# Attention in one core's kernel: GpSimd adds the exponentials of two of four key tiles, the product with ones runs over three; cosines go to VectorE, the rounded part to ScalarE

**Trace summary.** One profiled execution on the slowest core, in us unless ns is written; L12 is line 12 of the kernel. 1 busy time (PEld: TensorE's weight loads), 2 busy tenths in 40 slices (PEclk: granted clock), 3 DMA queues, 4 the chain that ended last, 5 costly groups with the idle time before them and its releaser, 6 DMA issues. The chain is left out here.

```text
span 2521.6 us, 37031 instructions
## 1 busy us (share of the span) xinstructions
PE 2158.0 (86%) x13484; PEld 1468.0 (58%) x13484; DVE 1413.8 (56%) x2130; ACT 983.6 (39%) x1819; POOL 1013.5 (40%) x684
## 2 busy tenths in 40 slices
PE   1984869999976999987969989989999958995898
PEld 1874754444375444433448768768778745764676
DVE  3443446777535677742434444444454458995995
ACT  1220004555500455542335435445355324532551
POOL 2220034776203476722313323223233236872893
PEclk9997878999987899998979999999999988998899
DMA  5563940111094011107442432332432329745781
GB/s 184 195 207 113 234 133 22 51 39 39 18 233 129 22 51 39 43 18 261 160 170 90 148 121 100 137 138 84 153 138 100 122 64 234 204 120 144 215 227 61
DMA packets 144745, 312.80 MB, mean 124 GB/s; under 512 B 21691, under 2 KB 35771, under 8 KB 136379
## 3 DMA queue, kind: packets, MB, share of 16 engines
q1 hardware_dynamic: 116442, 267.95, 34.5%
q10 hardware_dynamic: 28160, 43.00, 5.3%
HBM read 226.31 MB, written 71.99 MB: 118 GB/s over the span
## 5 line engine op out<-in xcount | busy, mean ns | idle before, releaser
L866 DVE TENSOR_REDUCE at_nm<-at_ps_a 128x1 f32<-128x512 f32 x512 | 326.3, 679 | 178.2 <-PE at_ps_a L720 178.2
L1279 DVE TENSOR_TENSOR ml_f_low<-ml_f,ml_f_high 128x512 fp32r<-128x512 f32 x128 | 177.1, 1384 | 398.3 <-ACT ml_f_high L1254 398.3
L1328 POOL TENSOR_TENSOR ml_ht_low<-ml_hf,ml_ht_high 128x512 fp32r<-128x512 f32 x128 | 166.1, 1298 | 553.9 <-ACT ml_hf L1251 553.9
L810 ACT ACTIVATE at_pt<-at_ps_c 128x512 f32<-128x512 f32 x512 | 278.0, 595 | 231.3 <-PE at_ps_c L737 231.3
L1250 ACT ACTIVATE ml_ht_high<-ml_ps_h,ml_b1t 128x512 fp32r<-128x512 f32 x128 | 88.3, 690 | 385.9 <-PE ml_ps_h L1189 319.2
L1200 PE MATMUL ml_ps_o<-ml_f_high,ml_ht_high 128*128 128x512 f32 x512 | 202.5, 396 | 38.6 <-DVE ml_f_low L1279 29.2
L561 PE MATMUL cv_ps_pc<-at_taps,cv_z 128*128 128x96 f32 x1248 | 155.0, 284 | 64.6 <-DMA cv_z<-z_scratch 63.4
L1189 PE MATMUL ml_ps_h<-ml_xt_high,ml_f_high 128*128 128x512 f32 x512 | 203.1, 397 | 3.4 <-DVE ml_xt_low L1289 3.4
L1200 PE MATMUL ml_ps_o<-ml_f_high,ml_ht_low 128*128 128x512 f32 x512 | 201.0, 393 | 0.0
L1200 PE MATMUL ml_ps_o<-ml_f_low,ml_ht_high 128*128 128x512 f32 x512 | 200.8, 392 | 0.0
L1189 PE MATMUL ml_ps_h<-ml_xt_high,ml_f_low 128*128 128x512 f32 x512 | 200.2, 391 | 0.0
(11 more groups left out here) (220 smaller groups left out, 5380.4 us busy)
## 6 DMA issues: line engine op xcount, KB each, us to landing
ml_f<-in_L_conv_fc_weight SPq DMA_DIRECT2D x64, 1024.0 KB, 4.9
cv_z<-z_scratch SPq DMA_DIRECT2D x104, 384.0 KB, 7.8
z_scratch<-pj_z SPq DMA_DIRECT2D x64, 384.0 KB, 2.3
at_ts<-at_q SPq DMA_DIRECT2D x64, 256.0 KB, 2.5
sa_xw<-x SPq DMA_DIRECT2D x36, 256.0 KB, 5.1
sb_xw<-x SPq DMA_DIRECT2D x36, 256.0 KB, 4.6
pj_x<-in_x SPq DMA_DIRECT2D x4, 2048.0 KB, 16.1
attended<-at_osb SPq DMA_DIRECT2D x32, 256.0 KB, 2.0
```

The source lines that it names most:

```text
L810: nc.scalar.activation(pt[:, t, h], ps_c[:, e % RING], ACT.Exp).then_inc(emptied, 1)
L866: nc.vector.tensor_reduce(nm[:, g % 2, t, h:h + 1], ps_a[:, e % RING], AX_X, ALU.max, negate=True).then_inc(maxed, 1)
L1279: nc.vector.tensor_tensor(f2p[1][:, s % 2], f2[:, s // CH % 2, s % CH], f2p[0][:, s % 2].bitcast(F32), ALU.subtract).then_inc(f2_low, 1)
L1328: nc.gpsimd.tensor_tensor(hT[1][:, s % 2], hf[:, s % 2], hT[0][:, s % 2].bitcast(F32), ALU.subtract).then_inc(h_low, 1)
```

**Starting point.**

| what | value |
|---|---|
| time, median of 3 | 2518.85 us (2517.76 to 2522.64) |
| the profiled execution, its span | 2523.39 us, 2521.6 us |
| busy: TensorE, VectorE, ScalarE, GpSimd | 86%, 56%, 39%, 40% |
| both attentions | about 395 to 665 us and 840 to 1130 us of the span |
| in 500 to 550 us: busy TensorE, VectorE, ScalarE, GpSimd | 49.67, 35.57, 29.21, 38.11 us |
| granted TensorE clock there | 1.00 |
| product with ones, 1024 records of matmuls | 136.3 us |
| maxima, 512 of them | 679 ns each |
| reciprocals, 64 of 128x256 | 1740 ns each |
| GpSimd, one operation of the rotation, 128x1024 | 2384 ns |

**Reference program.**

```python
B, C, F, W = (2, 8, 256, 512)      # batch, channels, features, positions
HEADS = 8                          # 32 features each

def _rope(t):
    ...
    rot = jnp.stack([-tp[..., 1], tp[..., 0]], axis=-1).reshape(t.shape)
    return t * cos.astype(t.dtype) + rot * sin.astype(t.dtype)

q = _rope(split_heads(_conv(_mcl(x, Wq, bq), q_conv_w, q_conv_b, 3)))
k = _rope(split_heads(_conv(_mcl(x, Wk, bk), k_conv_w, k_conv_b, 3)))
v = split_heads(_conv(_mcl(x, Wv, bv), v_conv_w, v_conv_b, 3))
qk = jnp.einsum('bceqd,bcekd->bceqk', q, k) / math.sqrt(h)
a = jax.nn.softmax(qk, axis=-1)
o = jnp.einsum('bceqk,bcekd->bceqd', a, v)
```

**Modification.**

- The product with ones runs over three tiles in place of four. GpSimd first adds the exponentials of tile 0 to those of tile 1 in place, for all four heads (128x2048), once the value products of both are done; ScalarE may refill tile 0 when that is done.
- The products with the values stay in the odd steps. The products with ones come in steps 0, 2 and 4 of the next group. Step 6 has neither.
- Of the rotation, the multiplication by the cosines (128x1024) goes to VectorE, after the maxima of step 1, for groups 4 to 15 of a batch; the rounded part (128x1024) goes to ScalarE as a copy, before the exponentials of step 4. GpSimd keeps the sines, one addition and the subtraction.
- The two reciprocals of a group are issued after the maxima of steps 6 and 7; before, after those of steps 4 and 5 (that of step 4 behind the splitting of the maxima, which stays in step 4).
- The copy of the sums by ScalarE moves to step 5, that of the products to step 2; the division of a group comes after the rotation of the group four ahead of it.

```diff
@@ -608,7 +608,7 @@
     HPF = HEADS // FH
     NG, STEPS, PER_G = C * FH, C * FH * 2 * WT, 2 * WT
     LEAD, RING, KEPT = 11, 3, 4
-    V_AT, M_AT, AV_LAG = 4, 6, 3
+    V_AT, M_AT, AV_LAG, SUM_LAG = 4, 6, 3, 5
     qk = [g_.sb(f"qk_{k}", [P, KEPT, 2, W], F32R) for k in ("high", "low")]
     TERMS = ((0, 0), (1, 0), (0, 1))
     ts = g_.sb("ts", [P, 2, 2, W])
@@ -634,6 +634,7 @@
     o_out = g_.sems("o_out", 2)
     set_up = g_.sem("set_up")
     rot0, roped_first = g_.sem("rot0"), g_.sem("roped_first")
+    cos_made, sin_made, whole_made, high_made, paired = (g_.sem(k) for k in ("cos_made", "sin_made", "whole_made", "high_made", "paired"))
 
     def scored_at(n, j):
         return (n + LEAD) * 2 + j
@@ -668,11 +669,11 @@
                 sp.wait_ge(divided, g + 1)
                 sp.dma_start(ad[b, g // FH, g % FH * P:(g % FH + 1) * P], osb[:, g % 2]).then_inc(o_out[g % 2], 16)
 
-            for g in range(KEPT):
+            for g in range(KEPT + 1):
                 swap(g)
             for g in range(NG):
-                if g + KEPT < NG:
-                    swap(g + KEPT)
+                if g + KEPT + 1 < NG:
+                    swap(g + KEPT + 1)
                 store(g)
             for k in range(2):
                 sp.wait_ge(o_out[k], NG // 2 * 16)
@@ -685,14 +686,28 @@
                 nc.gpsimd.tensor_tensor(tq[:, :], src, cos, ALU.mult).then_inc(rot, 1)
                 pool.wait_ge(swap_in[g % 2], (g // 2 + 1) * 32)
                 nc.gpsimd.tensor_tensor(ts[:, g % 2], ts[:, g % 2], sin, ALU.mult).then_inc(rot, 1)
-                if g >= KEPT:
-                    pool.wait_ge(filled, last_keys(g - KEPT))
                 pool.wait_ge(rot, 4 * g - 2)
                 nc.gpsimd.tensor_tensor(qk[0][:, g % KEPT], tq[:, :], ts[:, g % 2], ALU.add).then_inc(rot, 1)
                 nc.gpsimd.tensor_tensor(tq[:, :], tq[:, :], ts[:, g % 2], ALU.add).then_inc(rot, 1)
                 pool.wait_ge(rot, 4 * g)
                 nc.gpsimd.tensor_tensor(qk[1][:, g % KEPT], tq[:, :], qk[0][:, g % KEPT].bitcast(F32), ALU.subtract).then_inc(roped, 1)
                 pool.wait_ge(roped, g)
+
+            def rotate_rest(g):
+                pool.wait_ge(swap_in[g % 2], (g // 2 + 1) * 32)
+                nc.gpsimd.tensor_tensor(ts[:, g % 2], ts[:, g % 2], rope[:, 1:2, :].broadcast_to([P, 2, W]), ALU.mult).then_inc(sin_made, 1)
+                pool.wait_ge(sin_made, g - KEPT + 1)
+                pool.wait_ge(cos_made, g - KEPT + 1)
+                nc.gpsimd.tensor_tensor(tq[:, :], tq[:, :], ts[:, g % 2], ALU.add).then_inc(whole_made, 1)
+
+            def low_of(g):
+                pool.wait_ge(high_made, g - KEPT + 1)
+                nc.gpsimd.tensor_tensor(qk[1][:, g % KEPT], tq[:, :], qk[0][:, g % KEPT].bitcast(F32), ALU.subtract).then_inc(roped, 1)
+                pool.wait_ge(roped, g)
+
+            def pair_tiles(g):
+                pool.wait_ge(valued, g * WT + 2)
+                nc.gpsimd.tensor_tensor(pt[:, 1], pt[:, 1], pt[:, 0], ALU.add).then_inc(paired, 1)
 
             def divide(g):
                 pool.wait_ge(inverted, 2 * g + 2)
@@ -706,9 +721,14 @@
             for g in range(1, KEPT):
                 rotate(g)
             for g in range(NG):
-                divide(g)
-                if g + KEPT < NG:
-                    rotate(g + KEPT)
+                if KEPT <= g + KEPT - 1 < NG:
+                    rotate_rest(g + KEPT - 1)
+                pair_tiles(g)
+                if KEPT <= g + KEPT - 1 < NG:
+                    low_of(g + KEPT - 1)
+                if g:
+                    divide(g - 1)
+            divide(NG - 1)
 
         @block.tensor
         def _(pe):
@@ -762,15 +782,17 @@
                 ins.then_inc(valued, 1)
 
             def sums(g, t):
-                if t == 0 and g:
-                    pe.wait_ge(r_copied, g)
+                if t == 1:
+                    pe.wait_ge(paired, g + 1)
+                    if g:
+                        pe.wait_ge(r_copied, g)
                 for h in range(HPF):
                     ins = nc.tensor.matmul(ps_r[h * DH:(h + 1) * DH, :], ones[:, :], pt[:, t, h],
-                                           start=(t == 0), stop=(t == WT - 1))
+                                           start=(t == 1), stop=(t == WT - 1))
                 ins.then_inc(summed, 1)
 
             pe.wait_ge(set_up, 3)
-            for n in range(-LEAD, STEPS + AV_LAG):
+            for n in range(-LEAD, STEPS + SUM_LAG):
                 ahead = n + LEAD < STEPS
                 if ahead:
                     if (n + LEAD) % PER_G == 0:
@@ -790,8 +812,10 @@
                     for j in range(2):
                         below_maximum(n, j)
                 m = n - AV_LAG
-                if m >= 0:
-                    (sums if m % 2 else values)(m // PER_G, m // 2 % WT)
+                if 0 <= m < STEPS and m % 2 == 0:
+                    values(m // PER_G, m // 2 % WT)
+                if n >= PER_G and n % PER_G in (0, 2, 4):
+                    sums(n // PER_G - 1, 1 + n % PER_G // 2)
                 if n % PER_G == V_AT and 0 <= n // PER_G + 1 < NG:
                     turn_values(n // PER_G + 1)
                 if n % PER_G == M_AT and 0 <= n // PER_G + 1 < NG:
@@ -801,9 +825,8 @@
         def _(act):
             def exponentials(n):
                 g, t = n // PER_G, n // 2 % WT
-                k = g * WT + t
-                if k >= WT:
-                    act.wait_ge(summed, k - WT + 1)
+                if g:
+                    act.wait_ge(summed, 3 * (g - 1) + t) if t else act.wait_ge(paired, g)
                 for j in range(2):
                     e, h = turn["keys", n, j], n % 2 * 2 + j
                     act.wait_ge(filled, e + 1)
@@ -828,17 +851,23 @@
                 nc.scalar.copy(osb[:, g % 2], ps_o[:, :]).then_inc(o_copied, 1)
 
             def copy_sums(g):
-                act.wait_ge(summed, (g + 1) * WT)
+                act.wait_ge(summed, (g + 1) * 3)
                 if g >= 2:
                     act.wait_ge(divided, g - 1)
                 nc.scalar.copy(rsb[:, g % 2], ps_r[:, :]).then_inc(r_copied, 1)
 
-            for n in range(-LEAD, STEPS + AV_LAG + 1):
-                m = n - AV_LAG - 1
-                if m >= 0 and m % PER_G == PER_G - 2:
-                    copy_products(m // PER_G)
-                if m >= 0 and m % PER_G == PER_G - 1:
-                    copy_sums(m // PER_G)
+            def high_of(g):
+                act.wait_ge(whole_made, g - KEPT + 1)
+                act.wait_ge(filled, last_keys(g - KEPT))
+                nc.scalar.copy(qk[0][:, g % KEPT], tq[:, :]).then_inc(high_made, 1)
+
+            for n in range(-LEAD, STEPS + SUM_LAG + 1):
+                if n >= PER_G and n % PER_G == 2:
+                    copy_products(n // PER_G - 1)
+                if n >= PER_G and n % PER_G == 5:
+                    copy_sums(n // PER_G - 1)
+                if n % PER_G == 4 and KEPT <= n // PER_G + KEPT - 1 < NG:
+                    high_of(n // PER_G + KEPT - 1)
                 if 0 <= n < STEPS:
                     exponentials(n)
                 if n % PER_G == V_AT and 0 <= n // PER_G + 1 < NG:
@@ -879,17 +908,22 @@
                 piece = slice(k * (W // 2), (k + 1) * (W // 2))
                 nc.vector.reciprocal(rsb[:, g % 2, piece], rsb[:, g % 2, piece]).then_inc(inverted, 1)
 
+            def cosines(g):
+                dve.wait_ge(roped, g - 1)
+                nc.vector.tensor_tensor(tq[:, :], Q[:, 0:2, g % FH * C + g // FH, 0:W], rope[:, 0:1, :].broadcast_to([P, 2, W]), ALU.mult).then_inc(cos_made, 1)
+
             rotate_first()
             dve.wait_ge(set_up, 3)
-            for n in range(-LEAD, STEPS + AV_LAG + 3):
+            for n in range(-LEAD, STEPS + PER_G):
                 if n + LEAD < STEPS:
                     for j in range(2):
                         maximum(n, j)
                     if (n + LEAD) % PER_G == PER_G - 1:
                         split_maxima((n + LEAD) // PER_G)
-                m = n - AV_LAG - 2
-                if m >= PER_G - 1 and m % PER_G in (PER_G - 1, 0):
-                    invert((m - PER_G + 1) // PER_G, (m + 1) % PER_G)
+                if n % PER_G == 1 and KEPT <= n // PER_G + KEPT - 1 < NG:
+                    cosines(n // PER_G + KEPT - 1)
+                if n >= PER_G and n % PER_G >= 6:
+                    invert(n // PER_G - 1, n % PER_G - 6)
 
 
 def load_rope(nc, g, rope, tab):
```

**Predicted.** TensorE was taken to set the attention's pace, with VectorE close behind. The sum was 2518.9 us plus 5 us (reciprocals against the saved block) plus 10 us (cosines), given as 2533 us, between 2508 and 2552 us.

**Outcome.** The kernel needs nearly the same time, 0.32% more.

The changed kernel took 2526.86 us (median of 20, 2516.99 to 2544.2) beside 2520.15 us for the kernel before (median of 20, 2512.0 to 2525.43) on the same chips: a ratio of 1.0032, 95% interval 1.0018 to 1.0046. It is slower by 6.7 us, or 0.3%. Few as these microseconds are, they are the difference of two much larger moves.

What follows compares the result with a forecast made beforehand.

Steps and rivals of the forecast that it cites:

- 15 us of loss in the attention: Attention: 5 us slower from the reciprocals over 32 groups plus 10 us from the cosines, added to 2518.9 us.
- TensorE sets the pace, and a block of products is worth 1.00 us: Attention: TensorE at full clock sets the pace; one block fewer in each of 32 groups saves 1.00 us each, 32 us.
- The reciprocals in the short step 6 and in step 7 cost 1.15 us against 1.00 us gained: Steps 6 to 9: VectorE's reciprocals make TensorE wait 1.45 us instead of 0.3 us; 5 us slower over 32 groups.
- The cosines cost 0.4 us a group: VectorE, step 1 of 24 groups: cosines lengthened by memory sharing with GpSimd's sines; 10 us in all.
- range of 0.2 to 1.2 us: Cost of each cosine multiplication if sharing the memory with GpSimd lengthens it to between 1.5 and 2.5 us.
- ScalarE's and GpSimd's new work fits: Attention: the work newly given to ScalarE and GpSimd was supposed to fit; no time was added for it.
- The rest of the kernel stays as it is: Outside the attention: unstated; the sum adds only 5 and 10 us to 2518.9 us, with no term for other layers.

**Why the forecast had the right sign, and which steps of it missed.**

The forecast was 2533 us (2508 to 2552) and slower; measured were 2526.9 us, slower by 6.7 us. The sign and the range held. The sum behind it did not: it was 15 us of loss in the attention (2533.9 us, written down as 2533), where the changed kernel loses 23 us or more and gets 20 us back in another layer, the experts. That the time came as near to the forecast as 6 us is luck: a loss that was too small by a third or more and a gain that was not thought of nearly cancel. The sign does not rest on that luck, as without the gain the kernel would be slower still.

**The main cause.** For 24 of 32 groups, the length of a group is set by a row of work on GpSimd that ends in VectorE's cosines. After the value products of step 5, GpSimd adds the tiles (4.57 us), subtracts (2.38), divides (1.28) and multiplies by the sines (2.37), together 10.6 us. VectorE's cosines begin 1.14 us after the sines and end 1.10 us after they do; the cosines then last 2.33 us, where the same operation takes 1.22 us with GpSimd idle. Behind them stand the maxima that TensorE waits for, and 7.8 us after the cosines TensorE's next steps have ended in the value products that start the row anew: 10.6 + 1.1 + 7.8 = 19.5 us. The group went from 18.53 to 19.52 us, 24 x 0.99 = 24 us. With nothing but the division moved out of that row, into GpSimd's idle time, the sines ended before the cosines began, the cosines took 1.21 us, the group 18.62 us, and the kernel 2507.0 us: 20 us less. TensorE does not wait for the sines themselves; they count only because the cosines, and the maxima queued behind them, get no further while they run.

The Trainium skill has the behaviour, on its page "SBUF — State Buffer", section "🔬 SBUF: two separate sides": a VectorE operation with two SBUF inputs and a GpSimd operation that reads SBUF compete for one pair of ports, which whoever starts first holds for the whole instruction, while the other is fully blocked. The traces agree: whether the cosines began 1.14 us or 0.60 us after the sines, they ended 1.10 us and 1.08 us behind them, close to the 1.22 us that they take alone.

Point by point:

- *TensorE sets the pace, and a block of products is worth 1.00 us.* Right for the kernel before, but not after the change: with a fourth block put back into step 6 the changed kernel took 2525.7 us, the same. The saved block is hidden in a wait.
- *The reciprocals in the short step 6 and in step 7 cost 1.15 us against 1.00 us gained.* Right by itself: TensorE went from step 6 to step 9 in 7.34 us (7.4 forecast), and where the cosines were made short, by cutting GpSimd's sines to 2 of 512 columns, the group took 18.6 us (18.53 + 1.15 - 1.00 = 18.68 us by that sum). But it is the lower of two limits. With the reciprocals cut to almost nothing, the groups stayed at 19.5 us, because VectorE then only came earlier to cosines that waited for GpSimd, and these took 2.87 us. With both cut the group fell to 18.04 us.
- *The cosines cost 0.4 us a group, if sharing the memory stretches them to between 1.5 and 2.5 us.* The cause was right, the term mis-sized: they took 2.33 us, and with them short the group was 0.9 us shorter, 24 x 0.9 = 22 us instead of 10 us. A value near the lower end of the range of 0.2 to 1.2 us had been taken, without a reason. The traces of the changed kernel, and of the one with the reciprocals cut, show that the end of the cosines follows the end of GpSimd's row, whenever they begin, so the price lies in the order in time, which the prediction did not work out.
- *ScalarE's and GpSimd's new work fits.* This step failed for GpSimd. It fits by its sum, 13.0 of 19.5 us, with 5.3 us idle in one piece, but not by its order: four of its five operations stand in one row that the next group waits for. ScalarE's rounding (1.05 us a group) caused no wait that the runs had to explain.
- *The rest of the kernel stays as it is.* It was taken for granted and failed. The experts took 755.0 instead of 775.2 us. ScalarE's loop there had waited twice, 9.1 us each, at the jump back to its start, with no semaphore behind the wait; the change put 48 more of ScalarE's instructions ahead of the loop, and the wait was 0.66 us. With 48 empty instructions ahead of the loop and nothing else changed, the kernel before took 2498.75 us, 0.9917 of its time, with the same 755.1 us in the experts.

That makes the account: the first attention 11.3 us longer; the second as much, and 15 us more in the profiled execution, in which TensorE's clock fell at its end (0.51 of full speed for 20 us, after VectorE had gone idle and with TensorE itself busy throughout); the experts 20.2 us shorter. Six of its 20 executions had a mean granted clock of 0.929 to 0.931, the profiled one among them, the others 0.934 or more; that all six had the same fall is likely and not shown. With the sines cut short, the profiled execution had such a fall too (0.50 of full speed over 20 us) and took 2517.5 us, where the other four took 2503.8 to 2511.2 us. What lets the clock fall in some executions and not in others was not tried and stays open. Judged with the loop at the same place of the code, the change costs 28 us, not 6.7 us; going by the 14 executions with the higher mean clock (median 2524.5 us) it costs 26 us.

As for the wait at the jump, the Trainium skill's page "Runtime: NRT & Kernel Launch", section "🔬 Instruction fetch mechanics", says that an engine holds its program in two blocks of 256 instructions, filled in order, and that a jump to a place outside them waits for a fetch. The runs agree so far as they go: a loop of 323 instructions waited 9.1 us or 0.66 us at its jump back, with 48 instructions between the two places. Where the borders of the blocks lie no run here shows.

**What to carry to other kernels.**

When an engine of small load gets new work, do not add up its busy time: follow its operations in program order from the event that starts them to the one that another engine needs, and let a VectorE operation on two SBUF operands that starts against a GpSimd operation end only after that one, as the cosines did here. An operation that nobody waits for soon, such as the division here, belongs behind that row and not in it: 1.28 us of it cost 0.9 us a group. Even with that mended the change did not pay here: at the same place of ScalarE's code it was 8 us slower than the kernel before (2507.0 to 2498.75 us). And a few per mille in a long kernel can come from a loop that an edit has moved; compare the phases that the edit does not touch before you believe the total.

**What the runs showed of the hardware that was not expected.**

- A loop's jump back on ScalarE cost 9.1 us or 0.66 us, by nothing but where in the program the loop stood; 48 instructions more ahead of it made the whole kernel 0.8% faster (2498.75 to 2520.72 us).
- The recorded length of a blocked VectorE row holds the time for which it is blocked: 1.22, 2.33 and 2.87 us for the same cosines (alone, begun 1.14 us and begun 0.60 us after the sines), and no idle time before them that would name GpSimd. Only the ends of both engines' rows give the blocking away.
- With only the lower of two limits gone, the upper one took up all of the gain in the group: reciprocals from 1.74 to 0.15 us left the groups with cosines at 19.5 us.
